# The fifth group's exponentials ahead of the third merge's eviction, the seventh group's scores ahead of the fourth merge

## The chip, the cores and the metric

The kernel runs on one core of a Trainium2 chip. The metric is the time of one execution on the device in microseconds (us), lower is better; several executions of each kernel are timed and their median counts. Everything is float32.

## The reference

Input x has 8 sequences of 512 tokens with 128 features. The block is `x + attention(layernorm(x))`, then `x + experts(layernorm(x))`.

The attention has 8 heads; keys, queries and values have 64 features, and each head has 8 modes. Keys and queries are rotated by angles of each mode's own, and scaled to length one. For each (sequence, head, mode) a 64 x 64 state S runs over the tokens (this is the delta rule with a gate):

```
S = S * exp(g_t)                  # decay, one number per token and mode
kv = k_t . S                      # what the state holds for this key
S = S + k_t (v_t - kv) * beta_t   # write the rest
o_t = q_t . S                     # read
```

The outputs of the 8 modes are added with softmax weights, multiplied by a sigmoid gate and projected. The second half is a mixture of 8 experts, of which each token uses two.

## The kernel before

There are three parts. `prepare` makes keys, queries, values, gates and rotation tables and writes them to DRAM. `recurrence` does the delta rule. `experts` does the gate, the projection and the experts. The change is in `recurrence` alone.

**Tiling.** The recurrence runs over 64 steps, one for each (head, sequence), n = head x 8 + sequence. A step treats all 8 modes: modes in pairs on the upper and lower 64 partitions, 4 pairs side by side. Its 512 tokens are cut into 8 groups of 64 tokens, numbered c = 0 to 7; the fifth is c = 4, the seventh c = 6. Inside a group the token-by-token rule is turned into matrix products: a triangular matrix of key-key scores is inverted, and values and residuals are multiplied by that inverse.

**Stages.** For each step, in order:

- `transposes` (L1021) and ScalarE's copy `turned` (L787) bring keys and queries with features on partitions; VectorE rotates them (`products` L902 and L903, `total` L909) and multiplies the queries by their decay (`decayed`, L897).
- `scores` (L1059, L1063), 32 matmuls a group, make key-key and query-key products in one of three PSUM banks. `exponential` (L795), four ACTIVATEs a group, makes the decays in DB, for which GpSimd has first added a mask (`only_below`, L992, groups 0 to 3 and then 4 to 7). `take` (L885) on VectorE multiplies bank and decays and so frees the bank; group c can be scored only when take c - 3 is done.
- When all eight takes are done, VectorE inverts 32 x 32 triangles by elimination (`eliminate`, L922 and L923) and turns the result back (TM at L933, XO at L934).
- Four merges on TensorE make the inverse of 64 x 64 blocks out of those of 32 x 32: `merge(k, 0, 0)` and `merge(k, 0, 1)` (L1043), then `merge(k, 1, 0)` and `merge(k, 1, 1)` (L1045). The last argument is the half: groups 0 to 3 or 4 to 7. ScalarE evicts each (`merged`: L778 for the first two, L780 for the others) and negates the corner blocks in between (`first_block`, L771).
- The chain over the groups: `solve_values` (L1097), `read_state` (L1086) and `outputs` (L1132, L1134) of the group before, ScalarE's `residual` R (L808) and `decayed_state` Sdec (L815), `solve_reads` (L1106, needs R), `keep_state` (L1111, needs Sdec), ScalarE's copy of W (L863), `write_state` (L1120, needs W), and ScalarE's copy of S (L868), which the next group's read needs.

**Order.** Each engine's order is written by hand, and its queue is strictly in order; semaphores tie the engines. While TensorE and ScalarE work on the chain of step k, the scores, exponentials, takes and elimination of step k + 1 are done, the rotation and the first three groups' scores ("next 0" to "next 2") of step k + 2, and the transposes of step k + 3. The places for this foreign work on TensorE and ScalarE are the lists `PE_PLACES` and `ACT_PLACES` (L682 to L686), two entries for each group c. On TensorE entry 2c stands between `outputs` and `solve_reads` (for c = 0 ahead of `solve_values`), entry 2c + 1 between `keep_state` and `write_state` (for c = 0 behind `solve_values`). On ScalarE entry 2c stands behind the copy of W, entry 2c + 1 behind the copy of S. "merge" is merge (1, 1) on TensorE and its eviction on ScalarE. "exp", "score" belong to step k + 1, "keys" copies keys by token (L1078, L802).

**Around the change.** TensorE begins a step with merge (0, 0), score 3, merge (0, 1), score 4, merge (1, 0), score 5 (L1151 to L1160). ScalarE begins it with the four evictions and two negations that L848 to L853 list, then exponentials 4 and 5 (L854, L855). VectorE begins with takes 0, 1, 2, rotates a part, take 3, decays queries, take 4, and so on; the elimination ends its step. SyncE issues the loads behind the takes; every eighth step it also loads the next head's rotation tables (`load_tab`), behind the loads that wait for take 7 and for `total`, and ScalarE weighs them (`weigh`, L825).

Of the kernel before, what the change touches and what calls it, by code (L numbers as in the profile page):

```python
# [603 lines left out]
def recurrence(nc, sems, fresh, c_mat, ident, weight, KQ_s, V_s, G_s, EG_s, COL_s, TAB_s, O_s):  # L604

    GROUP = SUPER // 2
    with ExitStack() as ctx:
# [67 lines left out]
        def real(n):  # L675
            return 0 <= n < NSEQ

        def bank(n, c):
            return SP[(SUPER * n + c) % 3]


        PE_PLACES = [[], ["merge"], ["score 6"], ["score 7"], ["keys 0"], ["next 0"], ["keys 1"], [],  # L682
                     ["turn 0"], ["keys 2"], ["turn 1"], ["keys 3"], ["next 1"], ["turn 2"], ["next 2"], ["turn 3"]]
        ACT_PLACES = [["merge"], ["exp 6"], ["exp 7"], [], ["keys 0"], ["keys 1"], ["keys 2"], ["keys 3"],
                      ["turn 0"], ["keys 4", "next 0"], ["weigh 0", "keys 5", "turn 1"], ["weigh 1", "keys 6", "next 1"],
# [3 lines left out]
        with nc.Block() as block:  # L689
# [76 lines left out]
            def _(act):  # L766
                token_rows = PR[0][:, :].rearrange("p (z a f) -> p z a f", z=2, a=PAIRS)

                def first_block(e):
                    rows = slice(64 * e, 64 * e + C)  # L770
                    act.activation(XN[rows, :, :, 0:C], XO[rows, :, :, :], ACT.Copy, scale=-1.0).then_inc(act_m, 1)  # L771

                def merged(k, m, g):
                    cs = slice(GROUP * g, GROUP * g + GROUP)
                    act.wait_ge(pe_m, 4 * k + 2 * m + g + 1)
                    got = PR[g][:, :].rearrange("p (a c i) -> p a c i", a=PAIRS, c=GROUP)
                    if m == 0:
                        act.copy(ZM[:, :, cs, 0:C], got).then_inc(act_m, 1)  # L778
                    else:
                        act.activation(XN[:, :, cs, C:], got, ACT.Copy, scale=-1.0).then_inc(act_m, 1)  # L780

                def turned(t, r):
                    act.wait_ge(pe_t, 4 * t + r + 1)
                    if r == 0 and t:
                        act.wait_ge(rot_k, 2 * t)
                        act.wait_ge(rot_q, 2 * t)
                    act.copy(kqT[:, r, :], PR[1][:, :]).then_inc(act_t, 1)  # L787

                def exponential(n, c):
                    if c % GROUP == 0:  # L790
                        act.wait_ge(d_ready, 2 * n + 1 + c // GROUP)
                    if c == 0:
                        act.wait_ge(l_col, 16 * (n + 1))
                    for p in range(PAIRS):
                        last = act.activation(DB[:, p, c, :], DB[:, p, c, :], ACT.Exp, bias=col[:, n % 3, 0, p, c:c + 1])  # L795
                    last.then_inc(d_exp, 1)

                def keys_by_token(n, c):
                    if c % 2 == 0:
                        act.wait_ge(pe_kd, GROUP * n + c // 2 + 1)  # L800
                    for p in range(PAIRS):
                        last = act.activation(KD[:, n % 2, p, c, :], token_rows[:, c % 2, p, :], ACT.Copy, scale=col[:, n % 3, 2, p, c:c + 1])  # L802
                    last.then_inc(kd_done, 1)
# [14 lines left out]
                def weigh(h, i):  # L818

                    z, p = i // PAIRS, i % PAIRS  # L820
                    if i == 0:
                        act.wait_ge(l_tab, 128 * (h + 1))
                        if h:
                            act.wait_ge(rot_q, 2 * B * h)
                    act.activation(tab[:, 2 + z, p], tab[:, z, p], ACT.Copy, scale=weight[:, h, p:p + 1]).then_inc(weighed, 1)  # L825

                def prepare_part(k, what):
                    kind, i = (what + " 0").split(" ")[0:2]
                    i = int(i)
                    if kind == "weigh" and real(k + 2) and real(k + 3) and (k + 3) % B == 0:  # L830
                        weigh((k + 3) // B, i)
                    if kind == "merge" and real(k):
                        merged(k, 1, 1)
                    if kind == "exp" and real(k + 1):
                        exponential(k + 1, i)
                    if kind == "keys" and real(k + 1):
                        keys_by_token(k + 1, i)
                    if kind == "next" and real(k + 2):
                        exponential(k + 2, i)
                    if kind == "turn" and real(k + 3):  # L840
                        turned(k + 3, i)

                for k in STEPS:
                    if k == -2:
                        for i in range(2 * PAIRS):
                            weigh(0, i)
                    if real(k):
                        merged(k, 0, 0)  # L848
                        act.wait_ge(xt_done, 2 * k + 2)
                        first_block(0)  # L850
                        merged(k, 0, 1)
                        first_block(1)
                        merged(k, 1, 0)  # L853
                    prepare_part(k, "exp 4")  # L854
                    prepare_part(k, "exp 5")  # L855
                    for c in range(SUPER):
                        if real(k):
                            if c:
                                residual(k, c)
                                if c < WRITES:  # L860
                                    decayed_state(k, c)
                            act.wait_ge(pe_w, RUNS * k + c + 1)
                            act.copy(W[:, :, :], WP[:, 0]).then_inc(act_w, 1)  # L863
                        for what in ACT_PLACES[2 * c]:
                            prepare_part(k, what)
                        if real(k) and c < WRITES:
                            act.wait_ge(pe_f, WRITES * k + c + 1)
                            act.copy(S[:, (c + 1) % 2], KS[:, 1]).then_inc(act_f, 1)  # L868
                            act.wait_ge(act_f, WRITES * k + c + 1)
                        for what in ACT_PLACES[2 * c + 1]:  # L870
                            prepare_part(k, what)
                    if real(k):
                        act.wait_ge(pe_o, RUNS * (k + 1))
                        if k >= 2:
                            act.wait_ge(stored, 16 * (k - 1))
                        act.copy(O[:, k % 2], OB[:, :, :]).then_inc(act_o, 1)
# [129 lines left out]
            def _(pe):  # L1006
# [144 lines left out]
                for k in STEPS:  # L1151
# [9 lines left out]
                    for c in range(SUPER):  # L1161
                        if real(k) and c:
                            solve_values(k, c)
                            read_state(k, c)
                            outputs(k, c)
                        for what in PE_PLACES[2 * c]:
                            prepare_part(k, what)
                        if real(k):
                            if c == 0:
                                solve_values(k, c)  # L1170
                            else:
                                solve_reads(k, c)
                                if c < WRITES:
                                    keep_state(k, c)
                        for what in PE_PLACES[2 * c + 1]:
                            prepare_part(k, what)
# [408 lines left out]
```

## Time and profile before

| | us |
|---|---|
| median of 3 runs | 4353.59 |
| lowest, highest | 4347.05, 4381.92 |
| the profiled execution, and its span | 4385.0 |
| TensorE busy | 3813.9 (87%) |
| VectorE busy | 3552.6 (81%) |
| ScalarE busy | 2905.5 (66%) |
| GpSimd busy | 380.0 (9%) |
| mean granted TensorE clock | 0.927 |

The busy times are those of the profiled execution, over its whole span. The recurrence takes the stretch from 446 to 3867 us of it. Shares of busy time are means over stages that differ; which engine sets the pace in a stage is told by who waits for whom there. The granted clock is 1.00 at TensorE's upper level (2.4 GHz) and 0.50 at its lower (1.2 GHz); a value between is the mean of a stretch that has both.

### The profile page before, as it was taken

To read this page: it belongs to the slowest core of one execution; us is meant where nothing else is said; L and a number is where in the kernel's file an instruction comes from. 1 tells how busy PE (TensorE), PEld (TensorE's weight loads), DVE (VectorE), ACT (ScalarE), POOL (GpSimd) and SP (SyncE) were. 2 spreads that over 40 slices of the span, in tenths; PEclk is the share of its full clock that TensorE was granted. 3 is DMA by queue.
4 is the path that set the end of the run, shared out by engine and by line. 5 is a ranking of instruction groups with operands and counts; after the bars stand their busy time and mean duration, and the time that the engine had idled before them with its cause. 6 is when DMAs were issued, how large, how long until landed. Compare 5 with 4: busy or idle time off the path is not lost. (4 is left out here: it accounts for less than half of the span.)

```text
span 4385.0 us, 193447 instructions
## 1 busy us (share of the span) xinstructions
PE 3813.9 (87%) x85713; PEld 3121.1 (71%) x85713; DVE 3552.6 (81%) x6909; ACT 2905.5 (66%) x9768; POOL 380.0 (9%) x220
## 2 busy tenths in 40 slices
PE   5513898999999999998999899999998999979999
PEld 2203787788778878777877778777777787766666
DVE  5676898888889988888898889889898988835665
ACT  5743677777677777777776767777677777744443
POOL 1230010000001000000000001000000000000000
PEclk8756899999899999999999989999999999989999
DMA  4664122222222222222221222232222222121110
GB/s 115 166 173 118 49 57 76 57 57 62 70 57 57 69 69 60 62 53 68 57 66 48 75 57 57 59 77 65 53 58 68 66 56 61 45 67 32 34 34 8
DMA packets 311716, 289.21 MB, mean 66 GB/s; under 512 B 137816, under 2 KB 250336, under 8 KB 308832
## 3 DMA queue, kind: packets, MB, share of 16 engines
q1 hardware_dynamic: 310880, 276.83, 24.5%
q8 instruction: 675, 11.06, 1.1%
q14 instruction: 161, 1.32, 0.1%
HBM read 215.92 MB, written 60.82 MB: 63 GB/s over the span
## 5 line engine op out<-in xcount | busy, mean ns | idle before, releaser
L922 DVE TENSOR_TENSOR run_EL<-run_XL 128x30 f32<-128x30 f32 (+14 forms) x1920 | 643.4, 335 | 66.0
L923 DVE TENSOR_TENSOR run_XL<-run_XL,run_EL 128x30 f32<-128x30 f32 (+14 forms) x1920 | 637.3, 332 | 66.0
L1059 PE MATMUL run_SP<-run_KP 64*32 64x128 f32 x8192 | 581.4, 283 | 21.7 <-DVE run_KP L909 12.2
L992 POOL TENSOR_TENSOR run_DB<-run_DB,run_below 128x1024 f32<-128x1024 f32 x128 | 306.5, 2395 | 3213.9 <-DVE run_KP L909 1758.5
L795 ACT ACTIVATE run_DB<-run_DB,run_col 128x64 f32<-128x64 f32 x2048 | 541.4, 350 | 4.7 <-POOL run_DB L992 1.0
L885 DVE TENSOR_TENSOR run_SC<-run_SP,run_DB 128x512 f32<-128x512 f32 x512 | 341.0, 685 | 248.9 <-ACT run_DB L795 156.3
L1059 PEld LDWEIGHTS run_SP<-run_KP 64*32 64x32 f32 x8192 | 426.5, 111 | 94.5 <-issue 68.1
L802 ACT ACTIVATE run_KD<-run_PR,run_col 128x64 f32<-128x64 f32 x2048 | 481.9, 329 | 17.0 <-PE run_PR L1078 9.1
L808 ACT ACTIVATE run_R<-run_KS,run_col 128x64 f32<-128x64 f32 x1792 | 417.1, 325 | 83.2 <-PE run_KS L1086 83.0
L1063 PE MATMUL run_SP<-run_KP 64*32 64x64 f32 x8192 | 413.9, 231 | 8.6 <-issue 8.6
L815 ACT ACTIVATE run_Sdec<-run_S,run_decay 128x64 f32<-128x64 f32 x1536 | 416.3, 372 | 0.0
L1021 PE MATMUL run_PR<-ident,run_win 128*64 128x128 f32 x4096 | 288.4, 284 | 135.0 <-DMA run_win<-KQ_s 113.3
L868 ACT COPY run_S<-run_KS 128x256 f32<-128x256 f32 x448 | 167.3, 373 | 348.2 <-PE run_KS L1120 345.1
L1106 PE MATMUL run_WP<-run_R,run_XN 64*64 64x64 f32 x7168 | 302.4, 223 | 84.7 <-ACT run_R L808 73.5
L1097 PE MATMUL run_WP<-run_V,run_XN 64*64 64x64 f32 x8192 | 356.2, 229 | 16.8 <-issue 16.1
L902 DVE TENSOR_TENSOR run_tmpv<-run_tab,run_kqT 128x1024 f32<-128x1024 f32 x256 | 313.8, 1226 | 60.3 <-ACT run_kqT L787 58.0
L1132 PE MATMUL run_OB<-run_W,run_SC 128*64 128x64 f32 x4096 | 357.5, 232 | 4.5 <-issue 3.1
L1106 PEld LDWEIGHTS run_WP<-run_R,run_XN 64*64 64x64 f32 x7168 | 246.6, 135 | 158.6 <-ACT run_R L808 128.7
L1078 PE MATMUL run_PR<-ident,run_KP 64*64 64x64 f32 x8192 | 301.7, 224 | 56.3 <-ACT run_KD L802 51.9
L1021 PEld LDWEIGHTS run_PR<-ident,run_win 128*64 128x64 f32 x4096 | 229.6, 141 | 165.0 <-DMA run_win<-KQ_s 113.7
L1078 PEld LDWEIGHTS run_PR<-ident,run_KP 64*64 64x64 f32 x8192 | 267.4, 137 | 111.3 <-issue 101.6
L1097 PEld LDWEIGHTS run_WP<-run_V,run_XN 64*64 64x64 f32 x8192 | 307.6, 144 | 35.1 <-issue 34.9
(200 smaller groups left out, 7523.7 us busy)
## 6 DMA issues: line engine op xcount, KB each, us to landing
run_DB<-G_s SPq DMA_DIRECT2D x512, 128.0 KB, 2.9
run_EG<-EG_s SPq DMA_DIRECT2D x128, 512.0 KB, 6.7
KQ_s<-proj_win SPq DMA_DIRECT2D x32, 768.0 KB, 7.5
run_win<-KQ_s SPq DMA_DIRECT2D x64, 384.0 KB
run_tab<-TAB_s SPq DMA_DIRECT2D x64, 256.0 KB, 7.0
run_V<-V_s SPq DMA_DIRECT2D x128, 128.0 KB, 3.1
V_s<-proj_vv SPq DMA_DIRECT2D x64, 128.0 KB, 3.1
TAB_s<-tab_tab SPq DMA_DIRECT2D x64, 128.0 KB, 2.4
```

Of the source, the lines that this page charges most:

```text
L795: last = act.activation(DB[:, p, c, :], DB[:, p, c, :], ACT.Exp, bias=col[:, n % 3, 0, p, c:c + 1])
L802: last = act.activation(KD[:, n % 2, p, c, :], token_rows[:, c % 2, p, :], ACT.Copy, scale=col[:, n % 3, 2, p, c:c + 1])
L808: last = act.activation(R[:, p, :], KS[:, 0, p, :], ACT.Copy, scale=col[:, k % 3, 1, p, c:c + 1])
L815: last = act.activation(Sdec[:, p, :], S[:, c % 2, p, :], ACT.Copy, scale=decay[:, k % 2, p, c:c + 1])
L922: v.link(dve.tensor_tensor(e, bcast(XL[:, r + 1:, r], 2, done), bcast(XL[:, r, 0:done], 1, rows), ALU.mult))
L923: less = dve.tensor_tensor(XL[:, r + 1:, 0:done], XL[:, r + 1:, 0:done], e, ALU.subtract)
L1021: last = pe.matmul(PR[1][64 * e:64 * e + 64, 128 * i:128 * i + 128], win[:, i, off:off + DK], ident[:, :], start=True, stop=True)
L1059: pe.matmul(out[64 * e:64 * e + C, p].rearrange("p (z u) i -> p z (u i)", z=2), KP[f, key, p, t0:t1], KP[f, kq, p, t0:t0 + SPAN], start=Tr ...
L1063: last = pe.matmul(out[64 * e + C:64 * e + SPAN, p, 0::3, :], KP[f, key, p, t1:t1 + C], KP[f, kq, p, t1:t1 + C], start=True, stop=True)
L1078: last = pe.matmul(token_rows[f, z, p, :], KP[f, n % 3, p, t0:t0 + SPAN], ident[f, f], start=True, stop=True)
L1097: last = pe.matmul(WP[f, 0, p, :], XN[f, p, c, :], V[f, k % 2, c, :], start=(p == 0), stop=(c == 0 and p == PAIRS - 1))
L1106: last = pe.matmul(WP[f, 0, p, :], XN[f, p, c, :], R[f, p, :], start=False, stop=(p == PAIRS - 1))
```

## The change

Two places in the hand-written order move. No instruction is added or removed.

On ScalarE the exponentials of group 4 (of step k + 1) stand ahead of the eviction of merge (1, 0), where they stood behind it. On TensorE score 6 (of step k + 1) stands between `solve_values(k, 0)` and merge (1, 1). Before it stood at group 1, between `outputs` and `solve_reads`, where now nothing stands.

```diff
-        PE_PLACES = [[], ["merge"], ["score 6"], ["score 7"], ["keys 0"], ["next 0"], ["keys 1"], [],
+        PE_PLACES = [[], ["score 6", "merge"], [], ["score 7"], ["keys 0"], ["next 0"], ["keys 1"], [],
                      ["turn 0"], ["keys 2"], ["turn 1"], ["keys 3"], ["next 1"], ["turn 2"], ["next 2"], ["turn 3"]]
...
                         merged(k, 0, 1)
                         first_block(1)
+                    prepare_part(k, "exp 4")
+                    if real(k):
                         merged(k, 1, 0)
-                    prepare_part(k, "exp 4")
                     prepare_part(k, "exp 5")
```

## Rows read from the trace of the kernel before

**Rows 1.** Stretch, length; busy PE, PEld, DVE, ACT, POOL (instructions); clock; DMA share, GB/s

```profile
446.00:3867.00 3421.00, 3169.87 (x81676) 2700.50 (x81676) 2985.48 (x5596) 2449.77 (x8977) 295.79 (x125) 0.95 0.23 61
```

**Rows 2.** Waits: engine and line, released by, us in total, times, longest

```profile
DVE run_SC L885 <- ACT run_DB L795: 156.3, 63, 5.8
...
PE run_PR L1043 <- DVE run_TM L933: 13.8, 1, 13.8
...
ACT run_tab L825 <- DMA run_tab<-TAB_s: 13.2, 5, 3.5
...
PE run_SP L1059 <- DVE run_SC L885: 6.2, 10, 2.1
```

**Rows 3.** Timeline of VectorE, an undisturbed step: start, us, instruction [idle before, releaser]

```profile
2631.09 2.12 DVE L933 STREAM_TRANSPOSE run_TM<-run_XL 128x1024 f32<-128x1024 f32 x1
...
2645.13 0.69 DVE L885 TENSOR_TENSOR run_SC<-run_SP,run_DB 128x512 f32<-128x512 f32 x1 [2.34 <-ACT run_DB L795]
```

**Rows 4.** Timeline of TensorE, the same step: first merge, fourth merge, solve_reads of group 1

```profile
2636.99 1.20 PE L1043 MATMUL run_PR<-run_TM,run_SC 32*32 32x32 f32 x64
...
2644.83 2.05 PE L1045 MATMUL run_PR<-run_XO,run_ZM 32*64 32x32 f32 x64
...
2650.24 0.68 PE L1106 MATMUL run_WP<-run_R,run_XN 64*64 64x64 f32 x16
```

**Rows 5.** Busy time and clock: two whole steps, then stretches of low clock

```profile
2637.00:2687.10 50.10, 47.98 (x1304) 41.00 (x1304) 45.13 (x86) 38.44 (x143) 4.77 (x2) 1.00 0.23 62
2132.40:2191.60 59.20, 55.37 (x1303) 47.45 (x1301) 49.06 (x92) 38.64 (x143) 4.77 (x2) 0.86 0.20 53
...
2137.00:2154.10 17.10, 16.77 (x304) 15.19 (x306) 10.15 (x12) 8.15 (x25) 0.00 (x0) 0.50 0.13 36
...
2748.00:2758.20 10.20, 10.20 (x185) 9.28 (x178) 7.05 (x7) 6.26 (x24) 0.00 (x0) 0.50 0.04 10
...
sum 208.10, PE 207.59 PEld 189.37 DVE 130.74 ACT 108.11 POOL 0.00; mean PE 12.21 PEld 11.14 DVE 7.69 ACT 6.36 POOL 0.00
```

**Rows 6.** Timeline of ScalarE, the undisturbed step, from the third merge's eviction

```profile
2643.34 0.60 ACT L780 ACTIVATE run_XN<-run_PR 128x512 f32<-128x512 f32 x1 [1.32 <-PE run_PR L1045]
2643.96 2.02 ACT L795 ACTIVATE run_DB<-run_DB,run_col 128x64 f32<-128x64 f32 x8
...
2647.54 0.37 ACT L868 COPY run_S<-run_KS 128x256 f32<-128x256 f32 x1
2647.95 1.06 ACT L795 ACTIVATE run_DB<-run_DB,run_col 128x64 f32<-128x64 f32 x4
2648.91 0.91 ACT L808 ACTIVATE run_R<-run_KS,run_col 128x64 f32<-128x64 f32 x4
2649.70 1.07 ACT L815 ACTIVATE run_Sdec<-run_S,run_decay 128x64 f32<-128x64 f32 x4
```

**Rows 7.** Busy time in the stretches of score 6: 63 with sum, then the 19 longest

```profile
2649.24:2650.24 1.00, 1.00 (x37) 0.80 (x33) 0.97 (x2) 1.00 (x6) 0.00 (x0) 1.00 0.00 0
2701.55:2703.40 1.85, 1.85 (x34) 1.34 (x32) 1.06 (x1) 1.03 (x5) 0.00 (x0) 0.50 0.00 0
2757.09:2758.62 1.53, 1.53 (x34) 1.24 (x32) 0.00 (x0) 0.93 (x4) 0.00 (x0) 0.63 0.04 11
...
sum 70.55, PE 70.55 PEld 56.44 DVE 44.49 ACT 61.61 POOL 0.00; mean PE 1.12 PEld 0.90 DVE 0.71 ACT 0.98 POOL 0.00
...
sum 26.77, PE 26.77 PEld 21.38 DVE 7.94 ACT 17.91 POOL 0.00; mean PE 1.41 PEld 1.13 DVE 0.42 ACT 0.94 POOL 0.00
```

**Rows 8.** Timeline of TensorE, group 6, where nothing stands ahead of solve_reads

```profile
2678.82 0.68 PE L1106 MATMUL run_WP<-run_R,run_XN 64*64 64x64 f32 x16 [0.43 <-ACT run_R L808]
...
2679.77 0.70 PE L1111 MATMUL run_KS<-run_Sdec,ident 128*128 128x256 f32 x2 [0.26 <-ACT run_Sdec L815]
```

**Rows 9.** Timelines of ScalarE and TensorE at group 1 of a disturbed step

```profile
2756.96 1.07 ACT L815 ACTIVATE run_Sdec<-run_S,run_decay 128x64 f32<-128x64 f32 x4
...
2759.23 0.70 PE L1111 MATMUL run_KS<-run_Sdec,ident 128*128 128x256 f32 x2
```

## The prediction, made before the changed kernel was run

> **What bounds the kernel now.** I read the busy time of the recurrence stage first [rows 1]. TensorE is busy in 93% of that stage, VectorE in 87%, ScalarE in 72%: two engines are close to the bound, and the shares don't say which sets the pace. The table of waits [rows 2] does. VectorE stands still 156.3 us, 63 times, for the exponentials of ScalarE; this looks like the prize of the change. But the question is who waits for VectorE. TensorE waited for its transposes (TM) once, in the first step, and ten times, 6.2 us together, for a take; everything else that TensorE waits for is ScalarE or its own instructions. The VectorE rows of one undisturbed step [rows 3] say the same: TM is ready at 2633.21 (2631.09 + 2.12), and TensorE begins the first merge at 2636.99 [rows 4]. That is 3.8 us of slack. So the step of about 50.1 us [rows 5] is the in-order chain of TensorE with its ScalarE answers, and VectorE follows it. A wait taken from VectorE alone is worth nothing until it reaches that chain.
>
> **Part 1, the fifth group's exponentials ahead of the third merge's eviction (ScalarE).** Four ACTIVATEs move; none is added. ScalarE is free at 2642.02 (2643.34 less its 1.32 us of idle) and today begins them at 2643.96 [rows 6]. Eight take 2.02 us, so four take 1.01. They fit into the idle 1.32 us, and the eviction that they now precede stays where it is. The mask that they need was added by GpSimd much earlier; its other release, the end of the elimination, lies before TM [rows 3]. Cost on the chain: nothing; if the 1.32 us of cover were gone, at most 1.01 us per step, paid by the first solve. Gain: take 4 of VectorE, ready at 2642.79 (2645.13 less 2.34) [rows 3], can start at about 2643.2 in place of 2645.13, 1.9 us earlier. It is late again soon: the seventh and eighth exponentials come after copies that TensorE releases, and these get later (part 2). I take 1.5 us as what is left at take 7, between 0 and 1.9.
>
> **Part 2, score 6 ahead of the fourth merge (TensorE).** The same 32 matmuls run between the first solve and merge (1,1), in place of between the outputs of group 0 and the solve with residual 1. The score group takes 0.99 to 1.00 us at full clock [rows 7]. What it needs is there: take 3 is done before take 4 becomes ready. What it covered is the point. After write_state(0) ScalarE does in order the state copy (2647.54), the exponentials of group 6 (2647.95), R (2648.91, ends 2649.82) and Sdec (2649.70, ends 2650.77) [rows 6]. TensorE meanwhile issues solve, read, outputs and score 6, from 2649.24 to 2650.24 [rows 7], and goes on with R at 2650.24 [rows 4] without a wait. After the change the merge, write_state and the ScalarE chain move by the length of score 6, 1.00, so R ends at 2650.82, and outputs end where score 6 began plus 1.00, at 2650.24. TensorE waits 0.58, with the semaphore about 0.65. Then keep_state needs Sdec: that ends at 2651.77, while solve_reads is through at about 2651.5: another 0.3. These pauses exist already where nothing stands between outputs and solve: 0.43 us ahead of L1106 and 0.26 ahead of L1111 [rows 8]. So the step becomes longer by nearly the whole score group: 0.65 + 0.3, I take 0.97.
>
> At the low clock it is less, because TensorE takes longer and ScalarE doesn't. In a disturbed step Sdec ends at 2758.03 and keep_state starts at 2759.23 [rows 9]; the score group took 1.53 [rows 7]. The new keep_state comes at 2758.03 + 1.53 + 0.05 = 2759.61, 0.38 later. Of the 63 score groups [rows 7], 19 were stretched by the clock. Sum: 44 x 0.97 + 19 x 0.38 = **50 us**. Lower end 44 x 0.65 = 29 (the Sdec pause hidden), upper end 63 x 1.00 = 63.
>
> **What comes back.** (a) In five steps ScalarE waits for the new head's tables, 13.2 us, at most 3.5 [rows 2]. Their transfers are issued behind take 7 and the following products of VectorE. These steps end by the DMA, so the 0.97 isn't paid (5 us), and the DMA starts up to 1.5 earlier (up to 7 us): 12 us, between 0 and 18. (b) The ten waits for a take, 6.2 us [rows 2]: VectorE has more slack after the change; the shorter ones go: 3 us, between 0 and 6. (c) The clock. TensorE's granted clock is 0.50 (1.2 GHz) in stretches that begin in or behind the merges. Seventeen of at least 10.2 us make 208.1 us [rows 5]. In the step of 59.2 us the mean is 0.86, against 1.00 in that of 50.1 [rows 5]. The merges are the sparse part (32x32 operands [rows 4]), and in these steps two of them run at half clock with only a solve and one score group between them. The clock comes back in the work on group 1, score 6 among it: one stretch ends at 2758.20 [rows 5], inside a score group from 2757.09 to 2758.62, whose 1.53 us lie between 1.00 at full and 1.85 at half clock [rows 7]. With score 6 ahead of merge (1,1) the dense work comes sooner, and I expect each long stretch to end some 3.4 us earlier, a third of the shortest of them; this is where I choose. A microsecond at half clock loses 1 - 1.00/1.85 = 0.46 us: 17 x 3.4 x 0.46 = **27 us**. No row shows this order, so the ends are 0 and twice that, 54.
>
> Sum: 50 - 12 - 3 - 27 = **+8 us**. The profiled execution has 4385.0 us and would have 4393. It is 31 us above the median of the three runs, 4353.59, and 3 above their slowest. The terms are differences of a few per cent of the recurrence, so I add them to the median: **4362 us**.
>
> A rule speaks against this change. The Trainium skill (TensorE: Matmul & The Clock Gate, "A second HAM failure mode: psum-queue depth-cycling") says that frequent micro-idles of TensorE between groups of matmuls make its clock go back and forth between half and full. By it the two new pauses, in the densest place of the step, would bring new low stretches instead of shortening the old. The trace so far speaks against it: the step of 50.1 us holds pauses of the same kind [rows 8] at a clock of 1.00 [rows 5].
>
> **Rivals.**
> 1. The clock returns nothing: the pauses are paid, tables and takes help. 50 - 12 - 3 = +35, **4389 us**. For it: what starts the low stretches isn't touched; one begins at 2137.0, 4.6 us into the step from 2132.4 [rows 5], well ahead of the places that the change exchanges. Chance 0.17.
> 2. Slower: the pauses cost clock. If one step in three of the 44 gets a low stretch of 3.4 us at group 1, 15 x 3.4 x 0.46 = 23 on top of +35: +58, **4412 us**. It decides over 1% from six such steps on (6 x 1.6 = 9, 35 + 9 = 44). For it: outputs, solve and write_state with a pause of 0.65 between are thinner than today; against it, the same rows as above. Chance 0.12.
> 3. The clock returns double: 50 - 12 - 3 - 54 = -19, **4335 us**. The merges would be broken up so well that long stretches become single short ones. Chance 0.17.
> 4. VectorE sets the pace after all, and 1.5 us of each of the 63 waits comes off the step: -94, **4260 us**. Against it are the 3.8 us of slack at the merge and TensorE's almost missing waits for VectorE [rows 2, 3]. Chance 0.04. To it belongs the case that the change doesn't do what it says, VectorE waiting for take 6 or 7 in place of take 4: then the time is as in the forecast, since TensorE doesn't see it.
>
> **How the numbers follow.** The forecast's own case has 0.50. Within 1%, 43.5 us, is about what a measurement here can tell from no change; it spans 4310 to 4397. Forecast, rival 3 and most of rival 1 lie in it; the runs of before alone spread by 35 us. Faster by over 1% needs rival 4 or the far end of 3: 0.08. Slower by over 1% is rival 2 and the upper third of rival 1 (no help from the tables gives +47): 0.20. Within: 0.72. The range goes from 4320 (rival 3, with part of the spread) to 4410 (rival 2).
>
> **What the new profile would show.** Part 1 right: VectorE's wait for the exponentials falls from 156.3 us to under 60, or moves to takes 6 and 7, and TensorE's first merge starts even further behind TM. Part 2 right: L1106 waits for R some 45 times more than today, about 0.6 us each, and L1111 for Sdec as often, 0.3 each; undisturbed steps last 51.1 us in place of 50.1. Clock: less than 208 us in stretches of 10.2 us and longer, mean clock of the recurrence above 0.95. The prediction is wrong if undisturbed steps stay at 50.1 us (the cover wasn't needed), if they fall below (VectorE was the bound), or if the low stretches grow.

## The result, and the profile after

| | before | after |
|---|---|---|
| median us (9 executions each) | 4354.93 | 4393.71 |
| lowest, highest us | 4338.81, 4381.92 | 4386.33, 4405.62 |
| ratio, 95% interval | | 1.0081, 1.0057 to 1.0105 |
| profiled execution: span us, mean granted clock | 4385.0, 0.927 | 4391.9, 0.943 |
| TensorE busy us over the span | 3813.9 | 3769.9 |

The change costs 0.8%. The forecast was 4362 with a range of 4320 to 4410: the time lies in the range, 32 us above the point, and at the place of rival 1 (4389). The two medians are 39 us apart, the two profiled executions only 7. Where a later batch has a few executions in a slower state, the medians, clocks and ratios below leave them out.

The recurrence of the kernel after, in the view and the columns of [rows 1] (stretch, length, busy PE, PEld, DVE, ACT, POOL, clock, DMA), then a whole undisturbed step, which answers to [rows 5]:

```profile
446.00:3867.00 3421.00, 3120.38 (x81570) 2643.38 (x81570) 2995.28 (x5588) 2442.78 (x8962) 295.79 (x125) 0.97 0.23 61
...
2691.20:2742.40 51.20, 48.20 (x1303) 40.99 (x1301) 47.69 (x89) 38.43 (x143) 4.76 (x2) 1.00 0.24 61
```

TensorE is busy 49.5 us less than in [rows 1] in a stretch of the same length, at a clock of 0.97 in place of 0.95. Over the whole recurrence of each (63 steps from first merge to first merge: 3421.1 us before, 3427.5 after), which is the same work, it is busy 3169.9 and 3125.4 us, 44.5 less. The undisturbed step went from 50.1 to 51.2 us, at a clock of 1.00 in both.

The waits after (engine and line, released by, us in total, times, longest). The lines are one higher than before: L886 is take, L1107 `solve_reads`, L1112 `keep_state`:

```profile
DVE run_SC L886 <- ACT run_DB L795: 114.9, 113, 5.3
...
PE run_WP L1107 <- ACT run_R L808: 109.0, 198, 1.4
...
DVE run_tmpv L903 <- ACT run_kqT L787: 93.6, 62, 14.8
...
PE run_KS L1112 <- ACT run_Sdec L815: 49.9, 191, 0.3
...
PE run_WP L1107 <- issue: 20.9, 10, 3.2
...
PE run_SP L1060 <- DVE run_SC L886: 3.8, 3, 2.1
...
ACT run_tab L825 <- DMA run_tab<-TAB_s: 1.1, 2, 0.8
...
PE run_PR L1079 <- ACT run_KD L802: 39.0, 65, 2.0
```

And those of the kernel before that [rows 2] doesn't show:

```profile
PE run_WP L1106 <- ACT run_R L808: 73.5, 140, 1.4
...
DVE run_tmpv L902 <- ACT run_kqT L787: 58.0, 27, 15.0
...
PE run_KS L1111 <- ACT run_Sdec L815: 34.5, 133, 0.3
...
PE run_WP L1106 <- issue: 5.5, 8, 2.0
...
PE run_PR L1078 <- ACT run_KD L802: 51.9, 66, 4.7
```

TensorE's wait for R grew by 35.5 us and 58 instances, that for Sdec by 15.4 us and 58 instances: 50.9 us together, in 63 steps. The table wait of [rows 2] fell from 13.2 to 1.1, the takes' from 6.2 to 3.8. The table wait is ScalarE's; TensorE feels it where it waits for ScalarE's copies of the keys by token (KD; L1078, now L1079), and that wait fell by 12.9 us. VectorE's wait for exponentials fell by 41 us in total, but it is spread over 113 takes now, and the wait for the new kqT rose by 36: VectorE is earlier at one place and stands still at the next.

The place of the new pauses, in an undisturbed step of the kernel after (timeline of TensorE; start, us, instruction, in brackets the idle time before and its releaser):

```profile
2698.45 0.68 PE L1098 MATMUL run_WP<-run_V,run_XN 64*64 64x64 f32 x16
...
2700.06 2.19 PE L1046 MATMUL run_PR<-run_XO,run_ZM 32*64 32x32 f32 x64
2702.18 0.68 PE L1121 MATMUL run_KS<-run_W,run_KD 64*64 64x64 f32 x16
...
2705.24 0.68 PE L1107 MATMUL run_WP<-run_R,run_XN 64*64 64x64 f32 x16 [0.61 <-ACT run_R L808]
2706.18 0.70 PE L1112 MATMUL run_KS<-run_Sdec,ident 128*128 128x256 f32 x2 [0.27 <-ACT run_Sdec L815]
```

and ScalarE in the same stretch:

```profile
2702.91 0.37 ACT L869 COPY run_S<-run_KS 128x256 f32<-128x256 f32 x1
2703.31 1.06 ACT L795 ACTIVATE run_DB<-run_DB,run_col 128x64 f32<-128x64 f32 x4
2704.28 0.90 ACT L808 ACTIVATE run_R<-run_KS,run_col 128x64 f32<-128x64 f32 x4
2705.07 1.06 ACT L815 ACTIVATE run_Sdec<-run_S,run_decay 128x64 f32<-128x64 f32 x4
```

The four exponentials at 2703.31 stand between the copy of S and R. TensorE has its solve, read and outputs to do meanwhile, and they are 0.61 us too short; score 6 filled this before.

The low clock (TensorE at 0.50 of its full speed, 1.2 GHz). The sums over the stretches of low clock in the recurrence, for the kernel before all 43, for that after all 40 and then its 3 of 10.2 us and more, where [rows 5] has the 17 of before:

```profile
sum 310.30, PE 302.29 PEld 275.20 DVE 216.61 ACT 173.16 POOL 2.68; mean PE 7.03 PEld 6.40 DVE 5.04 ACT 4.03 POOL 0.06
```

```profile
sum 173.90, PE 172.71 PEld 150.90 DVE 142.46 ACT 93.42 POOL 2.94; mean PE 4.32 PEld 3.77 DVE 3.56 ACT 2.34 POOL 0.07
...
sum 30.70, PE 30.30 PEld 26.20 DVE 19.65 ACT 12.12 POOL 0.00; mean PE 10.10 PEld 8.73 DVE 6.55 ACT 4.04 POOL 0.00
```

There are nearly as many low stretches as before, but the long ones are nearly gone: 17 with 208.1 us became 3 with 30.7. Most are now of the shortest length seen, 3.4 us.

### The profile page after: what moved, and what is told of

Its sections match the earlier page's. It is cut to its first block and busy times, and to the rows that moved or that the text cites. A ratio compares the mean times of both kernels' runs of the same rounds, so it can differ in the third digit from the quotient of the medians.

```text
span 4391.9 us, 193447 instructions
## 1 busy us (share of the span) xinstructions
PE 3769.9 (86%) x85713; PEld 3068.4 (70%) x85713; DVE 3568.6 (81%) x6909; ACT 2902.6 (66%) x9768; POOL 379.2 (9%) x220
## 5 line engine op out<-in xcount | busy, mean ns | idle before, releaser
L886 DVE TENSOR_TENSOR run_SC<-run_SP,run_DB 128x512 f32<-128x512 f32 x512 | 343.1, 688 | 204.3 <-ACT run_DB L795 114.9
L1107 PE MATMUL run_WP<-run_R,run_XN 64*64 64x64 f32 x7168 | 305.6, 224 | 135.5 <-ACT run_R L808 109.0
L1107 PEld LDWEIGHTS run_WP<-run_R,run_XN 64*64 64x64 f32 x7168 | 249.4, 136 | 202.7 <-ACT run_R L808 173.0
L1079 PE MATMUL run_PR<-ident,run_KP 64*64 64x64 f32 x8192 | 299.9, 223 | 45.1 <-ACT run_KD L802 39.0
L1079 PEld LDWEIGHTS run_PR<-ident,run_KP 64*64 64x64 f32 x8192 | 265.6, 136 | 100.5 <-issue 90.7
L1087 PE MATMUL run_KS<-run_S,run_KP 64*64 64x64 f32 x7168 | 316.7, 228 | 12.1 <-issue 8.8
```

Of the source, the lines that this page charges most:

```text
L1079: last = pe.matmul(token_rows[f, z, p, :], KP[f, n % 3, p, t0:t0 + SPAN], ident[f, f], start=True, stop=True)
L1107: last = pe.matmul(WP[f, 0, p, :], XN[f, p, c, :], R[f, p, :], start=False, stop=(p == PAIRS - 1))
```

## Theories and experiments

**A**, mine: the pauses at group 1 are paid in full, the low clock gives part back, and the median differs from the profiled pair because executions of the kernel before differ in clock. **B**: the clock returned nothing, and the profiled pair met by chance (rival 1). **C**: part 1 costs, through ScalarE. **D**: the pauses cost clock (rival 2). None of the kernels leaves work out; all edits are moves in the order, against the kernel before unless said. Three batches ran, each beside the kernel before: its medians there were 4370.82, 4371.07 and 4388.62. The runs have ten executions each, where no other number is given.

### The kernel before once more

No edit.

> The kernel before, unchanged, for a second profile. If the clock of the first profile (320 us at 0.50 between 446 and 3900 us, against 184 us after the change) was that of a usual execution, this profile shows about 320 again. If executions of this kernel differ in it, as the 43 us between its fastest and slowest run suggest, it shows clearly less, 180 to 280 us, and a span nearer 4355 us. Time: ratio 1.000.

Measured: 4383.21, ratio 1.000 (0.9959 to 1.0042). The profiled span is 4384.7 us, at a clock of 0.927. Its low stretches make 307.1 us, 14 of them of 10.2 us and more. So the first profile was no exception in length, and the expectation of clearly less low time was a miss. But the executions beside it tell something else: 29 of the kernel before in this batch have a mean clock from 0.921 to 0.939, median 0.929, and a straight line through them gives 37 us less for each 0.01 more. In the other two batches the medians are 0.9305 and 0.926, the slopes 39 and 36. Both profiles of before fell below the median clock of the first two batches.

### Part 1 alone

```diff
+                    prepare_part(k, "exp 4")
+                    if real(k):
                         merged(k, 1, 0)
-                    prepare_part(k, "exp 4")
```

> Only the fifth group's exponentials move; score 6 stays where it covers R. Theory A (TensorE and ScalarE are the chain, VectorE follows): undisturbed steps stay at 50.1 us, VectorE's wait for the exponentials falls from 156 us to 60 or less or moves to its wait for kqT, and the time falls only by the table waits (up to 7 us) and the takes' waits (3 us): 4345 us, ratio 0.998. Rival B (VectorE sets the pace): 1.5 to 1.9 us of each of 63 steps, 4240 to 4260 us. Rival C (the eviction of the third merge is late now): up to 1.0 us a step, to 4400 us.

Measured: 4369.52, ratio 1.0003 (0.997 to 1.0037). Its waits:

```profile
DVE run_SC L886 <- PE run_SP L1064: 179.6, 83, 6.0
...
PE run_WP L1107 <- ACT run_R L808: 71.9, 140, 1.4
...
DVE run_SC L886 <- ACT run_DB L795: 29.3, 38, 3.2
```

VectorE's wait for exponentials falls from 156.3 [rows 2] to 29.3 us, and the wait of its takes for scores rises from 90.2 us to 179.6; that for kqT goes from 58.0 to 67.3. So 127 us of VectorE's waiting went at one place and 99 came at the next two. L1107 waits as before, and the time is the same. C falls, for part 1 by itself.

### Part 2 alone

```diff
-        PE_PLACES = [[], ["merge"], ["score 6"], ["score 7"], ["keys 0"], ["next 0"], ["keys 1"], [],
+        PE_PLACES = [[], ["score 6", "merge"], [], ["score 7"], ["keys 0"], ["next 0"], ["keys 1"], [],
```

> Only score 6 moves; the exponentials stay. Theory A: the whole slowdown of the change is here, and a bit more, since the table waits get no help from VectorE: undisturbed steps 51.1 us, TensorE's waits for R +35 us and for Sdec +15 us over the recurrence, time 4395 to 4410 us, ratio 1.009 to 1.013. Rival C (the exponentials' place costs): ratio near 1.000.

Measured: 4393.21, ratio 1.0051 (1.0018 to 1.0085), below the band expected.

```profile
DVE run_SC L885 <- ACT run_DB L795: 195.6, 72, 5.9
...
PE run_WP L1106 <- ACT run_R L808: 103.3, 191, 1.4
...
PE run_KS L1111 <- ACT run_Sdec L815: 48.3, 185, 0.3
```

The pauses are there (29.8 + 13.8 us more than before), and the low stretches are shorter:

```profile
sum 228.50, PE 223.89 PEld 194.02 DVE 151.07 ACT 120.72 POOL 1.82; mean PE 5.46 PEld 4.73 DVE 3.68 ACT 2.94 POOL 0.04
```

6 of them are of 10.2 us and more, against 17. The median clock of its executions is 0.9395 beside 0.929. So part 2 brings the pauses and gives clock back: against B. It isn't shown to be the whole effect: its median is 22 us above that of before, the changed kernel's in the second batch 31 us, and though the two intervals overlap, the stalls at group 3 that are told of below are only in profiles with both parts.

### The pause filled: score 7 where score 6 stood

With both parts of the change in place:

```diff
-        PE_PLACES = [[], ["score 6", "merge"], [], ["score 7"], ["keys 0"], ["next 0"], ["keys 1"], [],
+        PE_PLACES = [[], ["score 6", "merge"], ["score 7"], [], ["keys 0"], ["next 0"], ["keys 1"], [],
```

> As the changed kernel, but score 7 stands where score 6 stood, between outputs and solve_reads of group 1, and nothing between keep_state and write_state. Theory A: the cover is back; undisturbed steps 50.1 us again, waits for R and Sdec as before the change (76 and 33 us), and the lighter clock losses stay: 4310 to 4345 us, ratio 0.990 to 0.998. If the move of score 6 costs by something else than the missing cover (instruction fetch, its bank, the later fourth merge), the time stays at 4385 to 4400 us.

Measured: 4347.09, ratio 0.9935 (0.9897 to 0.9974). Waits, then an undisturbed step:

```profile
PE run_WP L1107 <- ACT run_R L808: 72.5, 140, 1.4
...
PE run_KS L1112 <- ACT run_Sdec L815: 34.4, 133, 0.3
```

```profile
2166.10:2216.20 50.10, 48.01 (x1304) 40.94 (x1302) 46.94 (x88) 38.40 (x143) 4.76 (x2) 1.00 0.22 62
```

Both waits are within 1 us of those before the change, the step is 50.1 us again, and the place between `keep_state` and `write_state` that score 7 left needed no cover. The clock keeps what part 2 gave (median 0.9385; 6 long stretches, 75.2 us). The two effects are separated: pauses +51 us, clock the other way.

### The changed kernel once more

No edit against the changed kernel.

> The changed kernel again, for a second profile beside the others. Theory: its pauses cost about 50 us and its clock gives back about 40 (median clock 0.941 against 0.929 of the kernel before, and 37 us for each 0.01 among the runs of the kernel before). So ratio 1.004 to 1.010, and stretches at 0.50 between 446 and 3900 us of 180 to 220 us in this profile too. If that profile was a lucky one, 280 us or more.

Measured: 4401.88, ratio 1.0083 (1.0046 to 1.012). The profiled span is 4395.5 us, at a clock of 0.942, with 2 long stretches (23.9 us) and 184.2 us low in all. The profiled pair is again close (4384.7 to 4395.5, +11), while the medians are 31 us apart: 0.927 to 0.942 of clock in the profiles, 0.9305 to 0.9405 in the medians. The difference of 0.005 is worth 18 to 20 us by the slopes, and +11 + 18 = +29, near the 31.

### Score 6 behind the fourth merge

With both parts of the change in place:

```diff
-        PE_PLACES = [[], ["score 6", "merge"], [], ["score 7"], ["keys 0"], ["next 0"], ["keys 1"], [],
+        PE_PLACES = [[], ["merge", "score 6"], [], ["score 7"], ["keys 0"], ["next 0"], ["keys 1"], [],
```

> As the changed kernel, but score 6 stands behind merge (1, 1) and not ahead of it: the cover is missing just the same (waits for R and Sdec +50 us against before), but the two long merges are not kept apart any more. If it is the dense block between the merges that raises the clock, the median clock falls back to 0.925 to 0.932 and the time rises to 4410 to 4440 us, ratio 1.011 to 1.018. If the clock gain comes from anything else (the pauses, the later steps), clock 0.938 or more and the time as after the change, ratio 1.004 to 1.010.

Measured: 4413.24 (4 executions), ratio 1.0105 (1.0043 to 1.0167). Same pauses (104.1 and 51.2 us), but the low stretches are nearly as long as before the change, all 41 and then the 15 of 10.2 us and more:

```profile
sum 280.00, PE 278.13 PEld 247.37 DVE 187.66 ACT 117.52 POOL 3.31; mean PE 6.78 PEld 6.03 DVE 4.58 ACT 2.87 POOL 0.08
...
sum 184.50, PE 184.50 PEld 164.18 DVE 108.06 ACT 68.79 POOL 0.00; mean PE 12.30 PEld 10.95 DVE 7.20 ACT 4.59 POOL 0.00
```

In this profile TensorE is as busy as before the change (3169.4 us over the 63 steps, against 3169.9). So the long stretches are broken up by the score group that stands *between* two merges, not by score 6 having left group 1. The median clock says it less sharply: 0.934 in the four executions, which lies between the two cases expected, with 0.9305 for the kernel before and 0.9405 for the changed one in the same batch. By the medians about two thirds of the gain need the block between the merges; where the rest comes from isn't shown, and the times of this run and of the changed kernel overlap within their intervals.

### Eight exponentials in the pause

With both parts of the change in place, to make the pause longer:

```diff
-        ACT_PLACES = [["merge"], ["exp 6"], ["exp 7"], [], ["keys 0"], ["keys 1"], ["keys 2"], ["keys 3"],
+        ACT_PLACES = [["merge"], ["exp 6", "exp 7"], [], [], ["keys 0"], ["keys 1"], ["keys 2"], ["keys 3"],
```

> As the changed kernel, but the eighth group's exponentials (exp 7) stand with exp 6 between ScalarE's copy of S and R of group 1. Theory A (what the missing score group exposes is the chain S, exp 6, R, Sdec on ScalarE): that chain is 0.96 us longer and nothing hides it, so undisturbed steps last 52.1 us in place of 51.2 and the time rises by 45 to 60 us to 4435 to 4455 us, ratio to before 1.014 to 1.020. If the ScalarE chain isn't what TensorE waits for there, nothing changes (ratio 1.004 to 1.010).

Measured: 4524.55 (4 executions), ratio 1.0375 (1.0297 to 1.0453), over twice what was expected. The pause itself, the wait in total, and one of the stretches that were not there before:

```profile
2340.64 0.78 PE L1107 MATMUL run_WP<-run_R,run_XN 64*64 64x64 f32 x16 [1.56 <-ACT run_R L808]
```

```profile
PE run_WP L1107 <- ACT run_R L808: 164.0, 205, 1.6
```

```profile
2323.50:2379.20 55.70, 51.38 (x1304) 43.00 (x1303) 47.80 (x89) 38.48 (x143) 4.76 (x2) 0.94 0.21 56
2341.10:2344.50 3.40, 3.22 (x42) 1.96 (x38) 0.99 (x2) 0.73 (x3) 0.00 (x0) 0.50 0.00 0
...
3735.70:3788.20 52.50, 48.23 (x1304) 41.00 (x1304) 47.80 (x89) 38.39 (x143) 4.76 (x2) 1.00 0.23 59
```

The wait grew by 55 us over the kernel after, as expected; the undisturbed step by 1.3 us. The rest is clock: TensorE is busy 66 us more over the 63 steps (3191.8 against 3125.4). There are 76 low stretches in place of 40, of which 29 begin 16 to 20 us into the step, 0.1 to 2.0 us behind the end of the pause of 1.6 us, each 3.4 us long. This is D's mechanism, at 1.6 us. At the 0.6 us of the change it isn't seen: none of its 40 low stretches begins there.

The same can be read off the changed kernel itself. In its recurrence TensorE has 136 pauses of 0.5 to 0.7 us, whatever ended them, and with one of them a low stretch begins in the pause or up to 2.2 us behind it; it has 14 pauses of 2 us and more, and with 13 of these one does. In the kernel before it is 2 of 77 and 10 of 11.

### Filled pause, exponentials 6 earlier

On top of the filled pause:

```diff
-        ACT_PLACES = [["merge"], ["exp 6"], ["exp 7"], [], ["keys 0"], ["keys 1"], ["keys 2"], ["keys 3"],
+        ACT_PLACES = [["exp 6", "merge"], [], ["exp 7"], [], ["keys 0"], ["keys 1"], ["keys 2"], ["keys 3"],
```

> As cover7 (score 7 covers R at group 1), with exp 6 moved too, ahead of the eviction of merge (1, 1), where ScalarE is idle. Theory A: VectorE gets take 6 earlier, which is worth nothing; R and Sdec come up to 0.3 us earlier under a cover that is already long enough, worth at most 0.1 us a step. Time as cover7, ratio 0.988 to 0.997. Rival (ScalarE's chain still shows at group 1): 0.3 us a step, 19 us less than cover7.

Measured: 4343.72, ratio 0.9937 (0.9897 to 0.9976): as without it. With score 7 in the gap, TensorE sees no R come late at group 1, and taking the exponentials away from ahead of R buys nothing.

### Exponentials 6 behind the copy of W

With both parts of the change in place:

```diff
-        ACT_PLACES = [["merge"], ["exp 6"], ["exp 7"], [], ["keys 0"], ["keys 1"], ["keys 2"], ["keys 3"],
+        ACT_PLACES = [["merge"], [], ["exp 6", "exp 7"], [], ["keys 0"], ["keys 1"], ["keys 2"], ["keys 3"],
```

> As the changed kernel, but exp 6 stands behind the copy of W of group 1, with exp 7, so that R of group 1 waits only for the copy of S and for read_state. Theory A: R can begin some 0.25 us earlier (copy of S ends, read_state takes 0.7, in place of exp 6's 0.97), so the pause ahead of L1106 at group 1 shrinks from 0.6 to 0.35 us in some 60 steps, the one ahead of L1111 stays: -15 us, ratio to before 1.001 to 1.007. If exp 6 doesn't matter there: ratio 1.004 to 1.010 as the changed kernel.

Measured: 4426.2, ratio 1.0078 (1.0046 to 1.0111); above the band expected, and no better than the changed kernel.

```profile
DVE run_SC L886 <- ACT run_DB L795: 255.3, 76, 8.6
...
PE run_WP L1107 <- ACT run_R L808: 94.2, 188, 1.4
...
ACT run_tab L825 <- DMA run_tab<-TAB_s: 22.5, 7, 4.3
...
PE run_SP L1060 <- DVE run_SC L886: 14.3, 32, 2.1
```

The wait for R fell by 15 us, as expected, but the time didn't follow. VectorE became late: its wait for exponentials more than doubled, and it came back on the chain as 10 us more ahead of scores and 21 us more for the tables. The slack of VectorE has an end, and this is what it looks like there.

### The pauses that were there already

On the kernel before, at groups 5 and 6 the exponentials stood in the same place between the copy of S and R:

```diff
-                      ["turn 0"], ["keys 4", "next 0"], ["weigh 0", "keys 5", "turn 1"], ["weigh 1", "keys 6", "next 1"],
+                      ["turn 0", "next 0"], ["keys 4"], ["weigh 0", "keys 5", "turn 1", "next 1"], ["weigh 1", "keys 6"],
```

> The kernel before, with the exponentials next 0 and next 1 moved from between ScalarE's copy of S and R (groups 5 and 6) to behind the copy of W, where ScalarE is idle for 1.3 us. Theory A (a pause is the ScalarE chain ahead of R, uncovered): the waits ahead of L1106 and L1111 in groups 5 and 6, 97 us in the kernel before, go nearly all, until VectorE with its wait for exp 4 sets the pace (about 49.7 us a step, against 50.1): 4290 to 4345 us, ratio 0.981 to 0.993. If TensorE's waits there aren't on the chain: ratio 1.000.

Measured: 4361.35, ratio 0.9935 (0.9903 to 0.9968), just short of the band expected.

```profile
PE run_SP L1059 <- DVE run_SC L885: 26.9, 26, 2.1
...
PE run_WP L1106 <- ACT run_R L808: 10.5, 19, 0.7
...
PE run_PR L1078 <- ACT run_KD L802: 72.6, 65, 5.9
```

The two waits fell by 94 us (73.5 + 34.5 to 10.5 + 3.4). The takes' wait took back 21. The wait for ScalarE's copies of the keys (L1078 for KD) took back another 21: the exponentials now stand ahead of the next such copy, and the pause ahead of it in each step went from 0.49 to 0.76 us. In all TensorE stands still 53 us less over the 63 steps (251.1 to 198.3). The clock took back 16: TensorE is busy 3185.5 us in place of 3169.9, with 382 us of low clock in place of 310. So the recurrence is 37 us shorter. The profiled executions are 35 us apart (4349.9 us at a clock of 0.917, against 4385.0 at 0.927), the medians 27, at 0.914 and 0.926.

### The same with part 1

> As free56, with the fifth group's exponentials ahead of the third merge's eviction as well (part 1 of the change alone). With TensorE's pauses gone, VectorE is the bound, and part 1, worth nothing in the kernel before (ratio 1.0003), now takes 1 to 1.5 us off each step: 60 us less than free56, 4240 to 4290 us, ratio 0.970 to 0.981. If VectorE still only follows: as free56.

Its edit is the last one with that of part 1. Measured: 4323.66 (4 executions), ratio 0.9825 (0.9764 to 0.9886).

```profile
DVE run_SC L886 <- ACT run_DB L795: 12.0, 15, 3.2
...
PE run_SP L1060 <- DVE run_SC L886: 8.9, 13, 2.1
```

Here part 1 seems to pay, since TensorE waited for takes. At nearly the same clock (0.916 and 0.917) the profiled executions are 12.7 us apart (4337.2 and 4349.9), and the wait for takes fell by 18. The medians are 38 apart, but at 0.9225 and 0.914 of clock, with four executions of the one; by the slope of 37 us per 0.01 the clock accounts for 31 of them, which leaves 6. So part 1 is worth some 6 to 18 us here, far from the 60 expected: VectorE was the bound for a small part of the time only.

### All together

Filled pause, exponentials 6 ahead of the fourth merge's eviction, and the pauses of groups 5 and 6 freed:

```diff
-        PE_PLACES = [[], ["merge"], ["score 6"], ["score 7"], ["keys 0"], ["next 0"], ["keys 1"], [],
+        PE_PLACES = [[], ["score 6", "merge"], ["score 7"], [], ["keys 0"], ["next 0"], ["keys 1"], [],
-        ACT_PLACES = [["merge"], ["exp 6"], ["exp 7"], [], ["keys 0"], ["keys 1"], ["keys 2"], ["keys 3"],
-                      ["turn 0"], ["keys 4", "next 0"], ["weigh 0", "keys 5", "turn 1"], ["weigh 1", "keys 6", "next 1"],
+        ACT_PLACES = [["exp 6", "merge"], [], ["exp 7"], [], ["keys 0"], ["keys 1"], ["keys 2"], ["keys 3"],
+                      ["turn 0", "next 0"], ["keys 4"], ["weigh 0", "keys 5", "turn 1", "next 1"], ["weigh 1", "keys 6"],
...
+                    prepare_part(k, "exp 4")
+                    if real(k):
                         merged(k, 1, 0)
-                    prepare_part(k, "exp 4")
```

> All that helped together: cover7x (scores 6 and 7 in their new places, exp 4 and exp 6 early) and next 0 and next 1 behind the copy of W. Theory A: cover7x's 4344 us less the pauses of groups 5 and 6 (97 us), as far as VectorE's own work, about 48 us a step, lets it: 4220 to 4270 us, ratio 0.965 to 0.977.

Measured: 4276.29 (4 executions, 4274.68 to 4284.74), ratio 0.9744 (0.9703 to 0.9785), the best of all; the ratio is in the band expected, the time 6 us above it. An undisturbed step and the waits:

```profile
3606.50:3655.40 48.90, 47.99 (x1302) 41.02 (x1300) 46.50 (x90) 38.63 (x143) 4.77 (x2) 1.00 0.25 64
```

```profile
PE run_WP L1107 <- ACT run_R L808: 10.7, 19, 0.7
```

TensorE is busy 48.0 of 48.9 us. The pauses for R and Sdec are nearly gone, and the clock (median 0.932, beside 0.926 for the kernel before) isn't worse for it.

## Why the prediction was right and wrong

**Part 2, right in mechanism and size.** +50 us was forecast for the two pauses, 50.9 measured; an undisturbed step of 51.1, measured 51.2; pauses of 0.65 and 0.3, measured 0.61 and 0.27. Filling the gap with score 7 takes all of it away, so it is shown. That the sum fits to 1 us has some luck in it: 44 full pauses were forecast and 19 of 0.38, and 58 more of each kind came, nearly all at full length, since few low stretches reach group 1 now; and one is 0.61 + 0.27 in place of the 0.97 taken.

**Part 1, right by itself.** Nothing on the chain; VectorE waits at the next take and at kqT instead. Shown by part 1 alone. Beside part 2 it isn't shown to be free (see the stalls at group 3). The test "under 60 us, or moves" came out as the second.

**Tables and takes, right.** Forecast -12 and -3, measured -12.1 (12.9 where TensorE feels it) and -2.4. In the second profiles of both kernels the table wait differs less, 12.8 and 4.5.

**Clock, right in direction, too small.** I took each of 17 long stretches as 3.4 us shorter, 27 us. In fact they broke up (17 to 3), as rival 3 had it. Over the 63 whole steps of the profiled pair, 44.5 us of busy time came back. The 0.46 us that a microsecond of low clock was taken to lose is too much: 136 us less of it gave 44.5, 0.33 each.

**Not foreseen.** TensorE's stalls ahead of L1107 that no releaser ends ("issue") went from 5.5 to 20.9 us. 18.7 of that lie in nine instances at group 3. They come again when the kernel is run again (22.9), with score 6 behind the merge (22.5) and with eight exponentials (21.8), not with part 2 alone and hardly with score 7 in the gap (8.6) or with exponentials 6 behind the copy of W (11.7). But such stalls stand all over the recurrence, and the prediction passed over them when it put all of TensorE's other waits down to ScalarE or TensorE itself: the kernel before has 84.7 us of them, its second profile 90.5, the changed kernel 99.8 and 99.5, part 2 alone 89.1, and with score 7 in the gap they are 96.9 though L1107 has few. So the change adds 9 to 15 us of them in all, beside the 6 by which two profiles of one kernel differ, and filling the gap moves them to other places more than it takes them away. The nine instances come at steps 1, 10, 14, 23, 27, 36, 40, 49 and 53, alternately 9 and 4 steps apart, in both profiles of the changed kernel. Why is open.

So for the profiled pair: 50.9 + 15.1 (all issue stalls) - 12.9 - 2.4 - 44.5 = +6.2, and the recurrence became 6.4 us longer (3421.1 to 3427.5). That the forecast sum of +8 met this is luck: two errors, +15 for the stalls and -17.5 for the clock, nearly cancelled.

**The step that failed** is "The terms are differences of a few per cent of the recurrence, so I add them to the median". The clock term isn't a difference that holds for every execution. It was read from an execution with a clock of 0.927, and I noted that this one was 31 us above the median without asking what made it so. Most of it is the low clock: over 29 executions 37 us for each 0.01. That an execution of before with more clock has fewer long stretches, hence less to give back, is argued: both profiles of before stand at 0.927. The kernel after, with its long stretches broken up, has 0.938 to 0.943 in its nine executions (4386 to 4406 us). The sum belonged on the execution in which its terms were read: 4385 + 8 = 4393, where 4393.71 came, and 4401.88 the second time. In the second batch the accounts are: profiled pair +11, clock difference smaller by 0.005, +18, medians +31. The clock of the first session's executions of before was not recorded; that it was about 0.933 is worked out from the slope, not shown, and it is an upper estimate: the changed kernel took 8 us more in the second batch at the same median clock (0.941 and 0.9405), so not all that differs between batches is clock.

**The rivals.** Rival 1 has the time (4389) and not the mechanism: the clock did return something, shown by part 2 alone and by score 6 behind the merge. Rival 3 has what became of the long stretches and not the time (4335): it took 54 us for the clock, where 44.5 came back, and had no term for the stalls. Rival 2 and the rule of the Trainium skill beside it (TensorE: Matmul & The Clock Gate, "A second HAM failure mode: psum-queue depth-cycling") asked that micro-idles between groups of matmuls cost clock. Pauses of 0.6 us don't in this kernel, pauses of 1.6 us do, in 29 of 63 steps. So the traces agree with the rule for the longer pauses and not for those that the change made; the section gives no length. Rival 4 (VectorE sets the pace) is refuted by part 1 alone.

**Open.** What starts the low stretches in the merges wasn't tried. Once the clock is low, TensorE is busy for 98 to 100% of such a stretch [rows 5] and the clock stays low all the same. What precedes it can be read off the trace, here for one of the two longest (TensorE's timeline, then the stretch):

```profile
931.87 0.28 PE L1043 MATMUL run_PR<-run_TM,run_SC 32*32 32x32 f32 x5 [1.52 <-issue]
```

```profile
932.10:949.20 17.10, 17.10 (x305) 15.46 (x304) 9.62 (x12) 8.54 (x26) 0.00 (x0) 0.50 0.11 34
```

An issue stall of 1.52 us stands inside the first merge, and the low stretch begins 0.2 us behind its end. In the kernel before, 32 steps have an issue stall of 0.5 us or more within their first 13 us, and 25 of these have a low stretch that begins within their first 14 us; of the other 31 steps 6 have one. In its second profile it is 25 of 35 and 7 of 28, in the changed kernel 18 of 29 and 5 of 34. So a stall is the likely start of most of them and can't be the only one. That is argued from the steps in which the two stand together; no run takes the stalls away. What makes the stalls, those at group 3 among them, is open.

## What to carry to other kernels

Before a block of filler work is moved, look at what the other engine does behind it: where an answer is due (here R and Sdec, behind ScalarE's exponentials), the filler isn't spare work but the cover, and the pause is its length less what is already slack. The gain of the move (clock) and the cover can be had together by putting another block in the old place. Look also at the engine's stalls that nothing releases: they take time, and the clock can fall behind them. When an instruction is moved from ahead of one answer, see which answer it now stands ahead of. And where executions of one kernel differ by a cause that the change touches, a term read from one execution is added to that execution, not to the median.

## What the runs showed of the hardware

- The kernel before has mean granted clocks from 0.921 to 0.939 from one execution to the next, and its time follows them, 36 to 39 us per 0.01. The changed kernel has 0.938 to 0.943 in its first nine and 0.935 to 0.943 in ten more, less than half that width.
- A pause of TensorE of 0.6 us ahead of group 1's solve brought no low clock in 63 steps; one of 1.6 us there brought 3.4 us of half clock in 29 of them. Of all 14 pauses of 2 us and more in the changed kernel's recurrence, 13 had a low stretch right behind them.
- One score group (1.0 us of 32 matmuls) between two merges took the long stretches from 17 (208.1 us) to 3 (30.7 us), and 2 (23.9 us) in a second profile; behind both merges it left 15 (184.5 us).
- Removing 94 us of waits for R and Sdec from the kernel before brought only 27: 41 us came back as other waits, and its recurrence has 21 low stretches of 10.2 us and more (276.5 us), that of before 17 (208.1). A denser chain alone didn't give a better clock here.
